# A graph network's count matrix: TensorE reads its own thresholds for free banks, in place of GpSimd's relay

### What does this kernel compute?

```python
edge_index = jnp.stack([src, dst])
x = _layernorm(x + _L0_gnn_ref(x, node_type_3, edge_index, edge_type_4, ...), axis=-1)   # attention over edges
...
# in _L1_gnn_ref
agg = jax.ops.segment_sum(x[src], dst, num_segments=N)
h = (1.0 + eps) * x + agg
h = jax.nn.relu(_batchnorm(h @ W1 + b1, g1, be1))
h = jax.nn.relu(_batchnorm(h @ W2 + b2, g2, be2))
return h + x
```

### Which lines change?

GpSimd's loop over the table goes. TensorE reads two entries of `room_i` in each round, beside the eight bank offsets that it reads already, and waits for `windows_taken` against each of the two values. `load_counts` checks each value against bounds when it runs; `load_regs` does not.

```diff
-            POOL_ = mybir.EngineType.Pool
...
-            pool.wait_ge(sem("plan_moved"), 176)
-            with pool.Fori(0, AROUNDS // 4) as i:
-                for n in load_counts(POOL_, room_i[:, bass.ds(i * 8, 8)], 1, NV // 2 + 4):
-                    pool.wait_ge(sem("windows_taken"), n)
-                    pool.sem_inc(sem("has_room"), 1)
...
                     regs = load_regs(PE_, region_i[:, bass.ds(k * STRIDE, STRIDE)], 7 * 512)
+                    rooms = load_counts(PE_, room_i[:, bass.ds(2 * k, 2)], 1, NV // 2 + 4)
                     for j in range(STRIDE):
                         if j % 4 == 0:
-                            pe.wait_ge(sem("has_room"), 2 * k + j // 4 + 1)
+                            pe.wait_ge(sem("windows_taken"), rooms[j // 4])
                             pe.wait_ge(sem("pairs_hot"), 2 * k + j // 4 + 2)
```

### What does the profiler show before the change?

One profiled execution on the slowest core, in us unless ns is written; L12 is line 12 of the kernel. 1 busy time (PEld: TensorE's weight loads), 2 busy tenths in 40 slices (PEclk: granted clock), 3 DMA queues, 4 the chain that ended last, 5 costly groups with the idle time before them and its releaser, 6 DMA issues.

```text
span 4170.3 us, 87203 instructions
## 1 busy us (share of the span) xinstructions
PE 3144.0 (75%) x21401; PEld 2109.5 (51%) x21402; DVE 3060.6 (73%) x10760; ACT 1257.9 (30%) x1960; POOL 1728.4 (41%) x1760
## 2 busy tenths in 40 slices
PE   5986888888888888888888853656666666599993
PEld 4764655565565556555655633224444444355551
DVE  2468877777777777777777776789999999633335
ACT  2640111111111111111111110339888889500005
POOL 3015777777777777777777754000000000000000
PEclk9997888878888888888888876669999999899996
DMA  5342433333333333333333320002222222455431
GB/s 140 122 167 81 114 111 112 112 113 111 111 112 111 113 111 112 111 111 111 112 112 111 112 55 19 0 1 116 116 116 110 114 115 111 175 216 216 189 136 31
DMA packets 169391, 465.50 MB, mean 112 GB/s; under 512 B 57047, under 2 KB 90323, under 8 KB 167074
## 3 DMA queue, kind: packets, MB, share of 16 engines
q0 software_dynamic: 82336, 223.26, 18.8%
q1 hardware_dynamic: 80734, 236.21, 14.8%
q10 hardware_dynamic: 6116, 4.21, 0.5%
HBM read 335.87 MB, written 130.13 MB: 112 GB/s over the span
## 4 chain that ended last, share of the span: by engine, by line
POOL 33%; PE 24%; DVE 21%; issue 15%; ACT 2%; DMA 2%; DVEq 1%; ACTq 1%; SPq 1%; POOLq 0%
POOL arena L627 33%; PE psum L1266 11%; DVE arena L1940 10%; PE psum L1251 3%; DVE work L1936 3%; PE psum L986 2%; PE psum L1054 1%; PE psum L990 1%; PE psum L1204 1%; ACT work L697 1%; PE psum L998 1%; PE psum L1102 1%; DVE work L1608 1%; DVEq L389 1%; DVE acc L1633 1%
## 5 line engine op out<-in xcount | busy, mean ns | idle before, releaser
L627 POOL DMA_INDIRECT arena<-kvtab,work x1664 | 1597.2, 960 | 741.2 <-issue 505.1
L697 ACT ACTIVATE work<-psum 128x784 f16<-128x784 f32 (+4 forms) x986 | 709.4, 735 | 526.4 <-PE psum L1043 326.9
L1054 PE MATMUL psum<-Qsplit,work 128*128 x5028 | 682.6, 251 | 148.4 <-DVE work L1648 84.4
L1102 PE MATMUL psum<-work 128*128 128x136 f32 x3360 | 719.9, 348 | 37.7 <-DVE acc L1633 21.9
L1251 PE MATMUL psum<-arena,work 128*128 128x392 f16 x2400 | 513.8, 346 | 277.0 <-DVE arena L1940 192.7
L1054 PEld LDWEIGHTS psum<-Qsplit,work 128*128 128x128 bf16 x5028 | 496.9, 99 | 340.3 <-issue 203.0
L1102 PEld LDWEIGHTS psum<-work 128*128 128x128 f32 x3360 | 553.1, 231 | 144.7 <-DVE acc L1633 109.9
L1940 DVE TENSOR_SCALAR arena<-arena,keyslot 128x392 f16<-128x392 f16 x2400 | 580.5, 315 | 0.0
L1251 PEld LDWEIGHTS psum<-arena,work 128*128 128x128 f16 x2400 | 319.6, 144 | 471.0 <-issue 452.1
L1633 DVE TENSOR_TENSOR acc<-psum,acc 128x136 f32 x1680 | 486.7, 290 | 92.0 <-PE psum L1102 56.5
L1648 DVE TENSOR_TENSOR work<-arena,psum 128x512 f32<-128x512 f32 x416 | 274.9, 680 | 346.9 <-DMA arena<-kvtab,work 325.2
(11 more groups left out here) (340 smaller groups left out, 2490.4 us busy)
## 6 DMA issues: line engine op xcount, KB each, us to landing
adj_d<-work SPq DMA_DIRECT2D x112, 784.0 KB, 3.3
work<-adj_d SPq DMA_DIRECT2D x8, 5488.0 KB, 16.2
arena<-adj_d SPq DMA_DIRECT2D x8, 5488.0 KB, 15.7
arena<-kvtab,work POOLq DMA_INDIRECT x1664
kvtab<-work SPq DMA_DIRECT2D x49, 512.0 KB, 2.6
list_d<-work SPq DMA_DIRECT2D x420, 4.5 KB
work<-reset_d SPq DMA_DIRECT2D x104, 64.0 KB
work<-rec_d SPq DMA_DIRECT2D x105, 56.0 KB
```

The source lines that it names most:

```text
L627: return pool.indirect_dma_start(to, None, table, bass.IndirectOffsetOnAxis(ap=idx, axis=0))
L697: return act.activation(to, of, ACT.Copy, **kw)
L1054: last = mm(bank[Q_BANK[q]][:, j * P:(j + 1) * P], hotT[:, t * P:(t + 1) * P], Qsplit[:, bass.ds(regs[t] * (3 * P) + part * P, P)], start= ...
L1102: mm(bank[5 + t % RING // 2][:, t % 2 * 256:t % 2 * 256 + SUMW], hot_step((u + 1) % 2, t), rows3[:, t, 0:SUMW], start=True, stop=True).the ...
```

### What were the times without the change?

| | before |
|---|---|
| time, median of 3 runs | 4167.89 us (4166.89 to 4170.52) |
| the profiled execution | 4172.1 us, span 4170.3 us |
| count matrix stage, first to last multiplication | 2805.5 to 3589.3 us of the span |
| L1251, multiplications of the stage | 2400, 513.8 us busy |
| L1940, one-hots of the stage | 2400, 580.5 us busy |
| L1936, joint one-hots of the stage | 300, 205.8 us busy |
| idle time of TensorE before L1251, put down to GpSimd's L689 | 73.7 us, 64 times |

### What happened to the run time?

New time over old: 1.0687, so slower.

The changed kernel took 4459.93 us (median; 4454.67 to 4462.32) against 4169.1 us before: ratio 1.0687, 95% interval 1.0674 to 1.0701. Before and after, the page shows the same work on every engine, and the difference lies in the count matrix stage. It ran from 2805.5 to 3589.3 us of the span, 783.8 us, and now runs from 2799.2 to 3872.0 us, 1072.8 us: 289 us more, or 3.58 us a round where it was 2.61.

A forecast was written before the change was run, and what follows sets the result against it. VectorE was taken to bound the count matrix stage at 2.62 us a round; TensorE's sequencer, 2.1 us plus 0.6 to 0.7, would pass it at 2.745, adding 37 us over 300 rounds: 4205 us, range 4163 to 4250.

The forecast's parts named there:

- What bounds the stage before: Count matrix stage: VectorE sets the pace at about 2.62 us a round; TensorE's sequencer needs about 2.1 us.
- Taking the relay away gains nothing: Count matrix stage: TensorE's waits for GpSimd's signal cost nothing today, so removing the relay gains nothing that reaches the end.
- The sum: TensorE's sequencer round: 0.6 to 0.7 us added to about 2.1 makes 2.745, 0.125 over the pace, 37 us over 300.
- The second load: TensorE's added register load of two counts in each round: 0.2 to 0.3 us.
- The two checks: TensorE's added range checks in each round: 147 + 18 ns each, 0.33 us for both.
- The price of four values: SyncE's register load of four values: 313 ns, the shortest, set beside 524 ns for eight to price two.
- The other side: TensorE's round stays within 2.62 us, load and checks hidden behind multiplications; about 4160 us at best; faster 0.06, unchanged 0.26.

### Why was the prediction right in its direction and far too small?

**The main cause.** The kernel is slower because TensorE's sequencer, with the register loads, additions, checks and waits shown above, became the limit of the stage that builds the count matrix. A turn of the loop is four rounds of eight multiplications. A turn of the sequencer's instructions, held up by nothing, took 8.35 us before and takes 13.18 us with the change, and VectorE, which set the pace, needs 10.44 us. The proof is a kernel that leaves GpSimd's relay and TensorE's waits as they were, adds no check, and only reads TensorE's eight bank offsets in loads of two, two and four in place of one of eight: it took 4454.69 us against 4459.93 us for the change and 4165.02 us for the kernel before beside it.

**What bounds the stage before: right.** The forecast had VectorE at 2.62 us a round and TensorE's sequencer at 2.1 us, with 0.5 us to spare. The trace has 2.61 and 2.09 (8.35 / 4). The slack is real: two loads of four offsets in each round raised the sequencer's turn to 9.43 us and left the stage at 784.2 us (783.8 before) and the kernel at 4162.06 us.

**Taking the relay away gains nothing: borne out, but not by a run of its own.** No kernel takes away the relay and leaves TensorE's sequencer its slack. What bounds the gain is VectorE's own idle time in the kernel before, since VectorE set the pace there (L1936 is its joint one-hot; busy, mean ns of one | idle before):

```profile
L1936 DVE TENSOR_TENSOR work<-arena 128x1024 f16<-128x1024 f16 x300 | 205.8, 686 | 18.8 <-PE psum L1251 17.5
```

Of the whole stage 17.5 us are put down to TensorE, so a shorter way for the signal could hardly have given back more than that. With the second load and the checks added and the relay kept, the kernel took 4486.56 us, 27 us more than the change, which has the same load and checks and no relay. This is the value of the old wait, which TensorE computes anew in each round in 0.095 us (0.095 x 300 = 28.5), and it shows only because the sequencer was by then the limit.

**The sum: the mechanism right, its terms mis-sized.** This is the step that failed. The forecast added 0.6 to 0.7 us to a round of 2.1 and came to 2.745 us, 37 us more in all. The round became 3.58 us, and the stage 289 us longer. Three terms were off:

- The second load was put at 0.2 to 0.3 us, drawn from loads of four and eight values by their number. It took 546 ns. On TensorE four and eight values took 334 and 592 ns, but a load of two lay off the line through them and took longer than one of four.
- The two checks were put at 0.33 us, the sum of their instructions. One was started every 0.285 us, so two took 0.57 us, as the sequencer spent about 58 ns between instructions that the durations do not hold. The second load has such gaps and an address to compute too, 0.18 us.
- Loads that last up to 1.7 us while a store's DMA packets run were not in the sum at all. Before, 85 of 300 loads took over 0.7 us and the slack hid them. After, nothing hides them: the mean round lies 0.28 us above the shortest, and 0.25 us of this are the longer loads. With stores of a quarter of the size the stage took 1015 in place of 1073 us.

The price of four values, from which the forecast drew that of two, was itself a single load: SyncE made two loads of four in the kernel before, and the forecast took the shorter, 313 ns. The other took 527 ns, so the number of values alone did not set the time even there:

```profile
L394 SPq TENSOR_LOAD <-arena x1: 527/527/527, 2802.7 to 2802.7; - x1
...
L394 SPq TENSOR_LOAD <-arena x1: 313/313/313, 3590.2 to 3590.2; - x1
```

The terms that are measured add up: 2.09 + 0.546 + 0.18 + 0.57 - 0.095 = 3.29 us, the shortest rounds are 13.18 / 4 = 3.295, and 0.28 on top, mostly for the slow loads, gives 3.58.

**The leverage.** Of 1.21 us added, 0.52 us were covered by slack. Because of this the errors counted in full: a forecast of 0.65 us for the addition left 0.13 us of loss a round, and the true one, with the slow loads, left 0.97. An error of less than a factor of two and a half in the addition became one of more than seven in the loss.

**The other side.** The rival was that the sequencer would hide enough of the second load behind running multiplications. Its loads did run beside them (one began at 3156.3 us while the multiplications of its round ran until 3156.9), but that saved nothing: in the trace after, none of the sequencer's register instructions begins during any of the stage's 600 loads, so the load lengthened the sequencer's own round, and it was the sequencer's round that had become the limit.

**The clock.** In the stage TensorE's granted clock went from 1.00 to 0.83 on average, a mix of 1.00 and 0.50, while TensorE's busy time fell from 65.46 to 55.00 us of 100. It is not what made the kernel slower: the second rounds of a turn that met no slow load took 3.23 us on average both wholly at 0.50 (22 rounds) and wholly at 1.00 (20 rounds). With the counts read once in a turn the clock was 0.80 in the same stretch, lower still, and the kernel 173 us faster:

```profile
3086.00:3186.00 100.00, 61.02 (x254) 38.18 (x255) 79.92 (x294) 74.92 (x94) 0.00 (x0) 0.80 0.24 96
```

Why the clock fell is not shown. The busy time of TensorE alone does not tell, as two loads of four offsets in each round left 60.78 us of 100 and a clock of 0.98.

Two kernels gave no measurement: the change with its checks left out, and the change with eight counts read once in a turn and not checked. So the price of a check, 0.285 us, is read from the traces, and no run measures it alone.

### What carries over to other kernels?

Before handing an engine's sequencer more work, write out its round: register loads, address sums, checks and the gaps between them, from one start to the next, and set it against the pace of the engine that leads; here what was below was free, and everything above was paid in every round. Take the duration of a load from many of the same number of values on the same engine, not from the shortest one, and read many values at once: eight counts in a turn in place of two in each round were worth 173 us here. When the profile says that an engine waits for another, look at what its own sequencer did in that gap first.

### What was not expected of the hardware?

- The time of a register load on TensorE did not simply rise with its size: 546 ns for two values, 334 ns for four, 592 ns for eight. On SyncE one load of four took 313 ns and another 527 ns. Why is open. Where the two values begin doesn't explain it: with loads of two, two and four the first two, one at the start of a group of eight values and one two values further, took 548 and 546 ns.
- A register load that met a burst of a store lasted up to 1.7 us in place of 0.6: 108 of 138 that overlapped one took over 0.7 us, none of the 462 others. How a store does this was not measured.
- A gap of about 58 ns stood between two register instructions of TensorE's sequencer, so a check of 151 + 18 ns took 0.285 us.
- The profile put 177.9 us of idle time before multiplications down to ScalarE after the change, and 196.6 us to GpSimd with loads of two and an untouched relay, while the sequencer hardly waited: from the end of a round's last load to the first multiplication's address it took 0.735 us on average against 0.722 in the best round, and 0.264 against 0.250.
